# Joining two partial column sums by a DMA instead of on TensorE

### What does this kernel compute?

```python
probs = jax.nn.softmax(scores, axis=-1)
values = jnp.einsum('bhqk,bhkd->bhkd', probs, v)      # column sums of probs, times v
...
x = x + _layernorm(_L0_attn_ref(_layernorm(x, axis=-1), L0_attn_w_qkv, L0_attn_w_o), axis=-1)
x = x + _layernorm(_L0_ffn_ref(_layernorm(x, axis=-1), L0_ffn_w1, L0_ffn_b1, L0_ffn_w2, L0_ffn_b2), axis=-1)
```

### What does the change do?

In all heads but the last, once GpSimd's six additions and the six adding DMAs of the head are done, GpSimd issues a seventh adding DMA, which adds pool_sum to dma_sum. TensorE sums units 14 and 15 and dma_sum, and no longer pool_sum. ScalarE's first scaling of a head, which overwrites pool_sum, waits for the seventh DMA of the head before. The counts of the other waits on the DMAs move from six to seven a head. The last head keeps the two tiles.

```diff
+    DMA_ADDS = SCALES
...
                 if i > 1:
-                    pool.wait_ge(dma_added, 16 * (ADDS * h + i - 1))
+                    pool.wait_ge(dma_added, 16 * (DMA_ADDS * h + i - 1))
...
+            def add_sums(h):
+                pool.wait_ge(pool_added, ADDS * (h + 1))
+                pool.wait_ge(dma_added, 16 * (DMA_ADDS * (h + 1) - 1))
+                pool.dma_start(dma_sum[:, :], pool_sum[:, :], accum_op=ALU.add).then_inc(dma_added, 16)
...
                         add_by_dma(h, u)
                         add_scaled(h, u - 1)
+                if h < LAST:
+                    add_sums(h)
...
             def sum_dma_adds(h, bank, start, stop=False):
-                pe.wait_ge(dma_added, 16 * (ADDS * h + len(by_dma(h)) - 1))
+                pe.wait_ge(dma_added, 16 * (DMA_ADDS * h + (DMA_ADDS if h < LAST else len(BY_DMA_LAST) - 1)))
...
                 sum_unit(h, 15, sum_bank, False).then_inc(c_added, 1)
-                sum_pool_adds(h, sum_bank, False)
                 sum_dma_adds(h, sum_bank, False, True)
...
                 else:
-                    act.wait_ge(dma_added, 16 * (ADDS * g + BY_DMA.index(u)))
+                    act.wait_ge(dma_added, 16 * (DMA_ADDS * g + BY_DMA.index(u)))
...
                 if u == BY_ACT[0]:
-                    need(act, pool_sum_read, h)
+                    need(act, dma_added, 16 * DMA_ADDS * h)
```

### What did one profiled run look like?

How to read it: one execution, slowest core, us unless ns; L and a number is a source line. 1 busy time by engine, 2 the same in 40 slices (tenths; PEclk the granted TensorE clock), 3 DMA queues, 4 the chain that set the end, 5 groups by cost and what they waited for, 6 DMA issues and landing times.

```text
span 1294.4 us, 18845 instructions
## 1 busy us (share of the span) xinstructions
PE 1250.7 (97%) x6362; PEld 990.0 (76%) x6362; DVE 1072.0 (83%) x2271; ACT 1011.6 (78%) x1969; POOL 991.7 (77%) x619
## 2 busy tenths in 40 slices
PE   5899999999999999999999999999999999997997
PEld 4667878778787878787787878787877877786997
DVE  7887878888887878788888878787888888787896
ACT  2788888788888878887888888788878888884442
POOL 4489988878787888888787878888887868482554
PEclk9999999999999999999999999999999999998999
DMA  3273646455363645364553636453645536463000
GB/s 114 73 168 79 130 90 123 98 107 112 81 130 67 127 93 111 79 122 101 104 111 82 131 68 125 94 105 84 127 94 103 106 75 130 103 142 115 10 26 33
DMA packets 70087, 128.46 MB, mean 99 GB/s; under 512 B 34732, under 2 KB 55084, under 8 KB 57320
## 3 DMA queue, kind: packets, MB, share of 16 engines
q0 software_dynamic: 14944, 103.82, 39.1%
q1 hardware_dynamic: 55048, 23.46, 7.1%
HBM read 21.23 MB, written 6.41 MB: 21 GB/s over the span
## 4 chain that ended last, share of the span: by engine, by line
PE 73%; ACT 12%; DVE 9%; issue 4%; POOL 1%; DMA 0%; POOLq 0%; ACTq 0%; DVEq 0%
PE ps_s L571 46%; PE ps_x L571 26%; DVE qmax L1134 4%; ACT probs L937 3%; ACT probs L941 3%; ACT probs L950 3%; ACT pool_sum L950 2%; DVE stats L1048 1%; DVE v_lo L1099 1%; DVE acc L1294 1%; ACT v_hi L899 1%; POOL rstd L415 1%; ACT c_row L959 1%; DVE probs L1060 0%; POOL hid_lo L544 0%
## 5 line engine op out<-in xcount | busy, mean ns | idle before, releaser
L1134 DVE TENSOR_REDUCE qmax<-ps_s 128x1 f32<-128x512 f32 x1024 | 684.3, 686 | 147.4 <-PE ps_s L571 145.3
L937 ACT ACTIVATE probs<-ps_s,negmax 128x512 f32<-128x512 f32 x512 | 348.5, 690 | 168.9 <-DVE negmax L1138 168.9
L493 POOL TENSOR_TENSOR pool_sum<-probs,pool_sum 128x2048 f32<-128x2048 f32 x95 | 448.0, 4716 | 33.4 <-ACT probs L950 33.3
L571 PE MATMUL ps_s<-k_hi,q_hi 128*128 128x512 f32 x1024 | 413.1, 403 | 8.7 <-ACT probs L937 5.3
L571 PE MATMUL ps_s<-k_lo,q_hi 128*128 128x512 f32 x1024 | 400.1, 391 | 0.0
L571 PE MATMUL ps_s<-k_hi,q_lo 128*128 128x512 f32 x1024 | 399.8, 390 | 0.0
L941 ACT ACTIVATE probs<-ps_s,negmax 128x1024 f32<-128x1024 f32 x256 | 288.0, 1125 | 0.0
L571 PEld LDWEIGHTS ps_s<-k_hi,q_hi 128*128 128x128 f32 x1024 | 192.1, 188 | 95.2 <-ACT probs L941 34.2
L479 POOL TENSOR_SCALAR probs<-probs,rinv 128x2048 f32<-128x2048 f32 x95 | 192.8, 2029 | 72.4 <-DVE rinv L1148 71.9
L571 PEld LDWEIGHTS ps_s<-k_hi,q_lo 128*128 128x128 f32 x1024 | 192.2, 188 | 41.9
L571 PEld LDWEIGHTS ps_s<-k_lo,q_hi 128*128 128x128 f32 x1024 | 192.7, 188 | 30.6
(11 more groups left out here) (181 smaller groups left out, 2042.2 us busy)
## 6 DMA issues: line engine op xcount, KB each, us to landing
dma_sum<-probs POOLq DMA_DIRECT2D x95, 1024.0 KB, 7.2
w_quantised<-quantised POOLq DMA_DIRECT2D x14, 256.0 KB, 2.7
ffn_raw<-in_w SPq DMA_DIRECT2D x9, 256.0 KB, 4.0
acc<-in_x SPq DMA_DIRECT2D x4, 512.0 KB, 5.4
wq_raw<-in_w_qk SPq DMA_DIRECT2D x16, 128.0 KB, 2.5
wk_raw<-in_w_qk SPq DMA_DIRECT2D x16, 128.0 KB, 2.5
wv_raw<-in_w_v SPq DMA_DIRECT2D x16, 128.0 KB, 2.1
wo_raw<-in_w_o SPq DMA_DIRECT2D x16, 128.0 KB, 2.0
```

The costliest lines, as they stand in the source:

```text
L493: pool.tensor_tensor(pool_sum[:, :], probs[:, buffer(h, u), :], pool_sum[:, :], ALU.add).then_inc(pool_added, 1)
L571: ins = pe.matmul(ps, a, b, start=first and i == 0, stop=last and i == n - 1)
L937: act.activation(probs[:, buffer(h, r), bank * BANK:(bank + 1) * BANK], score_bank(r, bank), ACT.Exp, bias=negmax[:, r % 2:r % 2 + 1], sca ...
L1134: dve.tensor_reduce(qmax[:, r % 2, bank:bank + 1], score_bank(r, bank), AX_X, ALU.max).then_inc(qmax_done, 1)
```

### How long did it take before?

| what | value |
|---|---|
| time, median of 3 runs | 1296.27 us (1294.81 to 1296.38) |
| profiled execution | 1296.25 us, span 1294.4 us |
| TensorE matmul busy | 1250.7 us (97%) |
| VectorE busy | 1072.0 us (83%) |
| ScalarE busy | 1011.6 us (78%) |
| GpSimd busy | 991.7 us (77%) |
| granted TensorE clock, mean | 0.994 |
| an adding DMA, 1 MB, 95 of them, median from issue to landing | 7.2 us |
| the chain that ended last | TensorE 73%, ScalarE 12%, VectorE 9%, issue 4%, GpSimd 1% |

### What happened to the run time?

New time over old: 1.0062, so slower.

The kernel after took 1304.39 us (median of 4 runs, 1303.44 to 1305.30) against 1296.33 us before (1294.81 to 1296.58): ratio 1.0062, 95% interval 1.0048 to 1.0077. It is about 8 us slower. The profiled execution took 1303.44 us, with a span of 1301.1 us against 1294.4, so the trace accounts for 6.7 us.

The account below looks back on a forecast made before the run. It took TensorE to set the pace through a head, but a chain over VectorE and ScalarE to bound where the matmuls go: 0 gained, 0 to 1 us lost, 1296.3 us, range 1293.0 to 1300.5.

Parts of the forecast that it names:

- The removed matmuls bring 0 of 12.8 us: Column sums after the fourth unit's scores: eight matmuls fewer, 0.85 us a head, gain nothing because TensorE waits for ScalarE's exponential.
- 3 to 5 us of slack for the new DMA: Middle head: new DMA lands near 682 us; TensorE needs its tile about 685.5, ScalarE writes GpSimd's tile from about 687.3.
- In the second head a microsecond may be lost: GpSimd, held back 2.6 us a head, has more quantising in the second head; 0 to 1 us lost there.
- 7.2 us to landing: Landing time from the profile, used for the adding DMA started at 667.46 us and the new one issued about 674.7.
- GpSimd's idle 2.32 us: Idle time before GpSimd's first scaling of the next head, said to help keep its 2.6 us delay from piling up.
- The strongest way to the other side: New DMA lands about 1 us after ScalarE wants the tile: 14 times 0.5 to 1 us, about 1306 us.

### Why was the prediction wrong?

The prediction said 1296.3 us (1293.0 to 1300.5), no change; the measured time is 1304.39 us. The sum was worked out on one head in the middle and carried to all; that head was read rightly, and two others are different.

**The main cause.** The loss has two parts. (1) In the third head TensorE waited 3.88 us for the second head's seventh DMA (the new one, which adds GpSimd's tile to the DMAs' tile) and then ran for a while at the lower clock; it cost about 4.4 us (4.8 by the lengths of the two heads around it). With the first head alone summed as before, without its seventh DMA, the kernel took 1299.93 us and not 1304.39. (2) The small load that brings a head's column sums back as 2048 single elements (c_col) landed in 8.4 us instead of 2.8 in the last head, as GpSimd's adding DMA now started together with it; it cost 2.3 us in the profiled execution and some 3 to 4 us in the median (1299.93 us became 1295.60 when GpSimd was freed as late as before in the last two heads). With both parts undone, and the seventh DMA kept in fourteen heads, the kernel took 1295.60 us against 1295.86 before.

- **"The removed matmuls bring 0 of 12.8 us": right.** TensorE waits at the end of that stretch for ScalarE's exponential. Left out with nothing in their place, the matmuls shortened no head in the middle: from one head's write to pool_sum to the next it took 71.08 to 71.14 us, before 71.10 to 71.18; only the first such stretch was 0.4 us shorter. The Trainium skill, "Trainium Kernel Development and Optimization", section "Performance Expectations", warns that matmul busy time is a bad metric for how close a kernel is to roofline. No run here measures that distance; what the traces show is that TensorE's 97% did not tell where it bounds: its busy time fell by 6.8 us while the span grew by 6.7.
- **"3 to 5 us of slack for the new DMA": right for the heads in the middle, wrong for the second.** In a middle head of the kernel after the new DMA was issued at 678.87 us and landed in 8.0 us, at 686.9; TensorE came to the tile at 689.95, 3.1 us later. For the second head the profile before had the numbers. In the middle head the last adding DMA starts at 667.46 us and TensorE comes to the tile at about 685.5, 18.0 us later. In the second head it starts at 171.55 us, and TensorE is there at about 187.4: 15.9 us for two landings of 7.2 us, 1.5 us of slack, and about 0.5 us of that goes to the issue.
- **"In the second head a microsecond may be lost": the step that failed.** It counted a delay, not a deadline. Before the change GpSimd idles nowhere in that head for more than 0.31 us until 163.78 us, and then once for 1.49 us behind a DMA, as it has 768 columns to quantise; so the 2.40 us by which the first head's seventh DMA held it up arrived whole at the end, as 2.69 us. From 174.24 us TensorE's 187.41 is 13.2 us away; needed were 6.95 for the last ordinary adding DMA, 0.53 to issue, and 9.53 for the seventh: 17.0 us. The difference, with 0.04 us until TensorE starts, is the 3.88 us of wait. With five of GpSimd's seven quantising operations on the second head's two pieces left out (about 11 us of its work), the wait was zero and the kernel took 1298.79 us.
- **"7.2 us to landing": mis-sized where it mattered.** The seventh DMA landed in 9.53 us there; with 7.2 the wait would have been about 1.5 us (an estimate from the sum above). Four loads of weights, 128 KB each, were issued at 184.07 to 188.22 us and ran beside it; before, the same kind of load took 2.5 us (wq_raw, median) and now 6.0. But four such loads stand beside the seventh DMA in the middle heads too, at the same distance (the first 2.34 us behind it at 678.87 us), and there it landed in 8.0 us; the last one, with no such load beside it, landed in 6.9 us. So about 1 us goes with these loads, and where the other 1.5 us come from stays open.
- **The clock, which the sum did not have.** It was granted in full until the end of the wait and was 0.59 of it on average in the 4.21 us behind, so part of that time was at the lower level, 1.2 GHz; the matmuls of the next scores took up to 0.63 us (the first 0.80) instead of 0.39, which cost some 1.7 us, an estimate from their starts. With a wait of 0.80 us in its place, the clock did not fall. The Trainium skill, "TensorE: Matmul & The Clock Gate", section "What's actually happening", says that throttled is the default state and activity releases it; the trace agrees, as the lower clock came after 3.88 us in which TensorE did nothing and the full clock was back at about 195.1 us, TensorE having done matmuls from 191.29 us on.
- **A price the sum did not have.** It asked what the change delays, and not what it makes earlier. GpSimd's first scaling in a head is released by TensorE's last read of dma_sum; 0.85 us earlier there moved the adding DMA from 0.93 us behind the load of c_col to the same moment. The row that the prediction quoted for GpSimd's idle 2.32 us named TensorE's sums as what ended it, so the link could be seen. With the matmuls left out and no DMA added at all, the kernel took 1301.15 us against 1295.78: this alone can cost more than 5 us.
- **The strongest way to the other side** was told as a DMA that lands about 1 us after ScalarE wants the tile in each head, because the one before it takes 9 us: about 1306 us. A late DMA was real, in one head; it held ScalarE for 2.25 us and TensorE for 3.88, and it was itself the slow one (9.53 us), while the one before it took 6.95. That 1306 lies near the measured 1304.39 us is chance.

### What carries over to other kernels?

Read the slack of a new transfer in the head, tile or iteration where the issuing engine is busiest, not in a typical one: an engine without idle time hands a delay on in full, and two delays of successive iterations add up at one deadline. Where a change makes an engine off the path earlier, look for the small, scattered transfers that its large ones will now meet; 0.9 us of distance was worth 2 to 4 us. And matmuls taken out of a stretch that waits for ScalarE brought nothing here, though TensorE was busy for 97% of the span.

### What was not expected of the hardware?

- A load of 2048 single elements (8 KB) lands in 2.7 to 3.4 us when a 1 MB adding DMA follows it by 0.35 to 1.2 us, and in anything from 2.9 to 8.4 us when that one starts within 0.1 us of it. It scatters from head to head at the same distance: in the kernel without the matmuls 4.5, 4.7, 5.2, 3.9 us in successive heads. It was worst in the third head (8.0) and in the last (8.2), and why there stays open; in the last head two loads of 1 MB follow at once.
- In the last head one of the two transfers pays. In the kernel before the load of c_col went 0.93 us ahead and landed in 2.8 us, and the adding DMA behind it took 14.3 us, for which GpSimd waited 4.06 us, off the chain that ended last; in the kernel after they started together, the load took 8.4 us and the adding DMA 9.2.
- The Trainium skill, "DMA: Bandwidth & Descriptors", section "Queues, rings and completion order", says that each DMA engine takes turns between its queues packet by packet and drains a packet before it switches. By that rule small elements queue behind the adding DMA's large packets (by the page of the profile after, the queue of GpSimd's DMAs moved 119.55 MB in 17104 packets, 7 KB each in the mean); the landings agree with it, but no run here isolates the turn-taking.
- The adding DMA of 1 MB from one tile to another landed in 6.9 to 9.5 us in the kernel after. Fourteen of the fifteen seventh DMAs have two to four loads of weights beside them and landed in 7.6 to 8.7 us, but for the second head's, 9.5; why that one took longer with its loads at the same distance stays open.
